# Another order of the pieces on all engines, other PSUM banks, and fillers in other places

### What is the reference?

```python
# block 0: latents x attend to concat(ctx, x); 16 heads of 16
q = latents @ q_w + q_b;  kv = h @ kv_w + kv_b
attn = softmax(mask(q k^T / 16)) @ v @ out_w + out_b + residual
out = gelu(rmsnorm(attn) @ mlp_w1 + mlp_b1) @ mlp_w2 + mlp_b2 + residual
# block 1
xa = layernorm(x);  sx = shift(xa) - xa
xxx = tanh((xa + sx * maa_x) @ maa_w1);  xm = xa + sx * (maa_stack + xxx @ maa_w2)   # five mixes
w = exp(-exp(time_decay + tanh(xw @ td_w1) @ td_w2));  r, k, v = xr @ Wr.T, xk @ Wk.T, xv @ Wv.T;  g = silu(xg @ Wg.T)
for t:  out_t = r_t (u * k_t v_t + s);  s = k_t v_t + w_t * s                        # 8x8 state for each of 32 heads
x1 = x + groupnorm(out) * g @ Wo.T
xc = layernorm(x1);  ...  return x1 + sigmoid(xr2 @ Wfr.T) * (square(relu(xk2 @ Wfk.T)) @ Wfv.T)
```

### Which lines change?

The five strings of order and the table of banks are replaced, and so is the table of fillers: 42 fillers become 33. No piece is added, removed or computed otherwise. Some moves: the 6 fillers ahead of 0:bias3 go, and 0:bias3 goes from behind 0:tr3 to behind 0:tr6; 0:coef, now with 4 fillers, goes ahead of 0:G and 0:vb1; 14 fillers ahead of 1:maa, 1:xp and 1:x4 become 6 ahead of 1:V; on ScalarE 1:sh0 and 0:G go ahead of 0:f4, and 1:row0 and 0:row1 come earlier; on VectorE 1:sx0 and 1:z go ahead of 0:kv3; 0:var1 goes ahead of 1:ga1; near the end 0:relu1 goes ahead of 1:lng1, and 1:row1 behind 1:lnr1.

```diff
--- before.py
+++ after.py
@@ -100,40 +100,40 @@
 BANKS = {
...
-        "td1": 4, "x4": 6, "R": 5, "K": 2, "td2": 6, "G": 0, "b4": 2, "b5": 6, "b6": 7, "b7": 5, "coef": 1, "red": 5, "cen1": 5, "cen2": 6,
...
-        "b5": 2, "b6": 4, "b7": 7, "td1": 4, "td2": 1, "K": 5, "R": 7, "G": 3, "red": 0, "coef": 1, "cen1": 5, "cen2": 3, "gvar1": 1, "gvar2":
...
+        "td1": 7, "x4": 5, "R": 2, "K": 0, "td2": 5, "G": 5, "b4": 6, "b5": 2, "b6": 7, "b7": 4, "coef": 0, "red": 1, "cen1": 1, "cen2": 3,
...
+        "b5": 7, "b6": 4, "b7": 2, "td1": 1, "td2": 6, "K": 6, "R": 4, "G": 5, "red": 6, "coef": 1, "cen1": 2, "cen2": 5, "gvar1": 0, "gvar2":
...
 }
-PE_ORDER = """0:q 0:k0 0:k1 0:sc0 0:v1 0:sc1 0:v0 0:tr1 1:q 0:tr2 0:tr0 0:bias 0:tr3 0:bias3 1:k0 1:k1 0:tr4 0:va0 0:tr6 0:tr5 0:tr7 1:sc0 0:va1 1:v0 0:o 0:bias2
-1:tr0 1:sc1 0:rms 1:tr1 1:v1 0:w0 1:tr2 0:w1 1:tr3 0:w3 1:tr4 1:va0 1:tr5 1:tr6 1:tr7 0:w2 1:va1 0:c0 1:o 0:c1 0:c2 1:rms 0:c3 0:sel 1:w0 0:mean0 1:w1
-1:w2 0:var0 1:c0 1:w3 1:c1 0:maa 1:c2 0:xp 1:c3 0:x4 0:V 1:mean0 0:td1 0:K 1:var0 0:vb0 0:td2 0:R 0:vb1 0:G 0:coef 1:maa 1:xp 1:x4 1:V 1:td1 1:K 1:vb0
-1:td2 0:ga0 1:R 1:vb1 0:ga1 1:G 0:cen2 0:cen1 0:gvar2 1:coef 0:gvar1 1:ga0 0:C2 0:C1 0:O1 0:O2 1:ga1 0:var1 0:var2 1:cen1 1:cen2 1:gvar1 1:gvar2 0:fk1
-0:fr1 0:fk2 0:fv1 1:C1 0:fr2 0:fv2 1:var1 1:C2 1:O2 1:O1 1:var2 1:fr1 1:fk1 1:fk2 1:fv1 1:fr2 1:fv2"""
-ACT_ORDER = """0:qt 0:kt0 0:kt1 0:ex0 0:ex1 0:ex2 0:vv1 0:ex3 0:vv0 0:pt1 0:ex5 0:ex4 0:ex6 0:ex7 0:pt3 1:qt 1:kt1 1:kt0 0:pt5 0:pt7 0:ev0 0:row0 0:ev1 1:ex0 1:ex1
-1:ex2 0:ysq 1:ex3 0:lna 1:ex5 1:ex4 1:pt1 1:vv1 1:ex6 1:vv0 1:pt3 1:ex7 0:ge0 1:pt5 1:ev0 1:pt7 0:ge1 1:ev1 0:ge2 1:ysq 0:ge3 1:lna 1:ge0 0:sq0 0:sel
-1:ge1 0:row1 0:lnr0 0:sh0 1:ge2 1:ge3 0:th 0:V 0:tw 1:sq0 1:lnr0 0:K 0:f0 0:f1 0:f2 0:e1 0:decay 0:R 0:f3 0:f4 0:f5 1:sh0 1:row0 0:G 1:th 0:f6 0:f7
-0:gw 1:V 1:tw 1:K 1:f0 1:f1 1:f2 1:e1 1:decay 1:R 1:f3 1:f4 1:f5 1:f6 1:f7 0:gsq2 1:G 0:lng2 0:gsq1 0:lng1 0:sq2 0:sq1 1:gw 0:lnr1 0:lnr2 1:gsq1
-1:gsq2 1:lng1 1:lng2 0:relu1 0:sg1 1:row1 0:relu2 1:sq1 0:sg2 1:lnr1 1:sq2 1:lnr2 1:sg1 1:relu1 1:relu2 1:sg2"""
-DVE_ORDER = """0:mask 0:mx0 0:mx1 0:mx2 0:mx3 0:in0 0:in1 0:mx4 0:mx5 0:mx6 0:in2 0:in3 0:mx7 0:pt2 0:fold0 0:in4 0:fold5 0:in5 0:in6 0:in7 0:pt0 0:pt4 0:pt6 0:at0
-1:mx0 1:mx1 0:at1 1:mx2 1:mx3 1:in0 1:in1 0:y 0:fold3 1:pt0 0:ysum 1:in2 1:mx4 1:mx5 0:yn 1:mx6 1:in3 1:in4 1:pt2 1:mx7 1:in5 1:in6 1:in7 1:pt4 1:pt6
-0:fold1 0:fold2 1:at0 1:at1 1:y 1:ysum 1:yn 0:x1 0:hm0 0:ct0 0:hv0 0:nm0 0:sx0 0:z 0:fold4 0:tm0 0:tm1 1:x1 0:tm2 1:hm0 0:tm3 1:ct0 0:tm4 1:hv0 1:nm0
-0:kv0 0:kv1 0:kv2 0:st0 0:kv3 0:st2 0:kv4 0:st3 1:sx0 0:gate 1:z 0:st1 0:st4 0:bonus 0:kv5 0:kv6 1:tm0 1:tm1 0:kv7 1:tm2 0:st7 0:st5 1:tm4 1:tm3 0:st6
-1:kv0 1:kv1 1:kv2 1:st1 1:st0 1:st2 1:kv3 0:sum1 1:kv4 0:sum2 1:st3 1:kv5 1:st4 0:gn2 1:st5 1:kv6 0:gn1 1:kv7 0:og2 0:og1 1:st6 1:st7 0:ct2 0:ct1
-1:gate 0:hv1 1:bonus 0:res1 0:hv2 1:sum1 1:sum2 0:nm1 0:sx1 0:xk1 0:nm2 0:xr1 0:sx2 0:xk2 1:gn1 0:xr2 1:og1 1:gn2 0:fin1 1:ct1 1:og2 1:hv1 0:res2
-0:fin2 1:ct2 1:nm1 1:hv2 1:sx1 1:xr1 1:xk1 1:nm2 1:sx2 1:xk2 1:res1 1:xr2 1:res2 1:fin1 1:fin2"""
+PE_ORDER = """0:q 0:k1 0:k0 0:sc0 0:v0 0:v1 0:sc1 0:tr0 0:bias 0:tr1 1:k0 1:q 0:tr2 0:tr3 1:k1 0:tr5 0:tr4 0:va0 0:tr7 0:tr6 0:bias3 0:va1 1:sc0 1:v0 0:o 1:tr0
+0:bias2 1:sc1 0:rms 1:v1 1:tr2 1:tr1 0:w3 1:tr3 0:w0 0:w1 1:va0 1:tr6 1:tr5 1:tr4 1:tr7 0:w2 1:va1 0:c0 1:o 0:c1 0:c2 1:rms 0:c3 1:w0 0:mean0 0:sel
+1:w1 0:var0 1:w3 1:w2 1:c0 0:maa 1:c1 0:xp 1:c2 1:c3 0:V 0:td1 1:mean0 0:x4 0:K 1:var0 0:vb0 0:td2 0:R 0:coef 0:G 0:vb1 1:maa 1:xp 1:V 1:td1 1:x4 1:K
+1:vb0 0:ga0 1:td2 1:R 0:ga1 1:vb1 0:cen2 0:cen1 1:G 0:gvar1 0:gvar2 1:coef 0:C1 0:O2 1:ga0 0:O1 0:var1 0:C2 1:ga1 0:var2 1:cen1 1:cen2 0:fk1 1:gvar2
+1:gvar1 0:fr1 0:fk2 0:fv1 1:C1 0:fr2 1:C2 0:fv2 1:var1 1:O1 1:O2 1:var2 1:fr1 1:fk1 1:fk2 1:fv1 1:fr2 1:fv2"""
+ACT_ORDER = """0:qt 0:row1 0:kt1 0:kt0 0:ex0 0:ex1 0:vv0 0:vv1 0:ex2 0:ex4 0:ex3 0:pt1 0:ex5 0:ex6 0:ex7 0:pt3 1:qt 0:pt5 0:pt7 1:kt0 1:kt1 0:ev0 0:ev1 1:ex0 1:ex1
+1:ex2 0:ysq 1:vv0 1:ex3 0:lna 1:ex4 1:vv1 1:ex5 1:ex6 1:pt1 1:pt3 1:ex7 0:row0 0:ge1 1:pt7 1:pt5 1:ev0 0:ge0 1:ev1 0:ge2 1:ysq 0:ge3 1:lna 1:ge0 0:sq0
+0:lnr0 0:sh0 1:ge1 0:th 0:sel 1:ge2 1:ge3 0:tw 1:row0 0:V 1:sq0 1:lnr0 0:K 0:f0 0:f1 0:f2 0:f3 0:e1 0:decay 0:R 1:sh0 0:G 0:f4 0:f5 0:f6 1:th 1:tw
+0:f7 1:V 0:gw 1:K 1:f0 1:f1 1:f2 1:e1 1:f3 1:decay 1:R 1:f4 1:f5 1:f6 0:gsq2 1:f7 1:G 0:gsq1 0:lng1 0:lng2 0:sq1 0:lnr1 0:sq2 1:gw 0:lnr2 1:gsq2
+1:gsq1 0:relu1 1:lng1 1:lng2 0:sg1 0:relu2 0:sg2 1:sq1 1:lnr1 1:row1 1:sq2 1:lnr2 1:sg1 1:relu1 1:relu2 1:sg2"""
+DVE_ORDER = """0:mask 0:mx0 0:mx1 0:in0 0:in1 0:mx2 0:mx3 0:mx4 0:pt0 0:fold0 0:in2 0:mx5 0:in3 0:mx6 0:in4 0:mx7 0:in5 0:pt2 0:in6 0:in7 0:pt4 0:pt6 0:at0 0:fold5
+1:mx0 0:at1 1:mx1 1:mx2 1:in0 1:mx3 0:y 1:in1 1:pt0 0:ysum 1:in2 0:fold3 1:mx4 1:mx5 1:mx6 0:yn 1:in3 1:in4 1:in5 1:mx7 1:pt2 1:in6 1:in7 1:pt6 1:pt4
+1:at0 1:at1 1:y 1:ysum 0:fold1 1:yn 0:x1 0:hm0 0:fold2 0:ct0 0:hv0 0:nm0 0:fold4 0:sx0 0:z 0:tm0 0:tm1 0:tm2 1:x1 1:hm0 0:tm3 1:ct0 0:tm4 1:hv0 1:nm0
+0:kv0 0:kv1 0:kv2 0:st1 0:st2 1:sx0 0:st0 1:z 0:kv3 0:gate 0:st3 0:bonus 0:kv4 0:kv5 0:kv6 1:tm0 1:tm1 0:st4 1:tm2 1:tm3 0:st5 0:kv7 1:tm4 0:st6 0:st7
+1:kv0 1:kv1 1:kv2 1:kv3 1:st2 1:st0 0:sum1 0:sum2 1:st1 1:kv4 1:kv5 1:st3 1:st4 1:kv6 0:gn1 0:gn2 1:kv7 0:og1 0:og2 1:st5 0:ct1 1:st6 0:hv1 1:st7
+1:gate 0:ct2 1:bonus 0:nm1 0:hv2 0:sx1 1:sum1 1:sum2 0:xk1 0:nm2 0:xr1 0:sx2 1:gn1 0:xk2 0:xr2 1:og1 0:res1 1:gn2 1:og2 1:ct1 0:fin1 1:hv1 0:res2
+0:fin2 1:ct2 1:nm1 1:hv2 1:sx1 1:xr1 1:xk1 1:nm2 1:sx2 1:xk2 1:xr2 1:res1 1:res2 1:fin1 1:fin2"""
 POOL_ORDER = """0:pn0 0:pn1 0:pn2 0:pn3 0:pn4 0:pn5 0:pn6 0:pn7 1:pn0 1:pn1 1:pn2 1:pn3 1:pn4 1:pn5 1:pn6 1:pn7 0:xm0 0:xm1 0:xm2 0:xm3 0:xm4 0:rk 0:rs0 0:rs1 0:rs2
-0:rs3 1:xm0 1:xm1 1:xm2 0:rs4 0:rs5 1:xm3 1:xm4 0:rs6 0:rs7 1:rk 1:rs0 1:rs1 1:rs2 1:rs3 1:rs4 1:rs5 1:rs6 1:rs7"""
-SP_ORDER = """0:h 0:mask 0:loadx 0:loadv 0:s0 0:loado 0:loadc 1:s0 1:h 0:row0 0:loadw 0:loadf 1:row0 0:loadm 0:loadr 0:row1 1:row1 0:store1 0:store2 1:store1
+0:rs3 1:xm0 1:xm1 1:xm2 1:xm3 0:rs4 1:xm4 0:rs5 0:rs6 0:rs7 1:rk 1:rs0 1:rs1 1:rs2 1:rs3 1:rs4 1:rs5 1:rs6 1:rs7"""
+SP_ORDER = """0:h 0:loadx 0:s0 0:row1 0:mask 0:loadv 0:loadc 0:loado 1:h 0:loadr 0:loadw 1:s0 0:loadf 1:row1 0:row0 1:row0 0:loadm 0:store1 0:store2 1:store1
 1:store2"""
-WARM = {(0, "q"): 17, (0, "k0"): 1, (0, "bias3"): 6, (1, "maa"): 7, (1, "xp"): 3, (1, "x4"): 4, (1, "coef"): 3, (0, "C2"): 1}
+WARM = {(0, "q"): 17, (0, "k1"): 1, (1, "tr0"): 1, (0, "coef"): 4, (1, "V"): 6, (0, "gvar1"): 2, (0, "C1"): 1, (1, "cen1"): 1}
```

### Where does the old version spend its time?

How to read it: one execution, slowest core, us unless ns; L and a number is a source line. 1 busy time by engine, 2 the same in 40 slices (tenths; PEclk the granted TensorE clock), 3 DMA queues, 4 the chain that set the end, 5 groups by cost and what they waited for, 6 DMA issues and landing times.

```text
span 156.3 us, 2964 instructions; the slowest of 8 cores (155.4 to 156.3 us)
## 1 busy us (share of the span) xinstructions
PE 143.9 (92%) x1062; PEld 106.5 (68%) x1062; DVE 96.8 (62%) x212; ACT 96.6 (62%) x295; POOL 51.9 (33%) x53
## 2 busy tenths in 40 slices
PE   7997899999999999999999998869989798999890
PEld 2454687488888878788868756436645465699790
DVE  0011757247843533341619779999899999988952
ACT  3062999958999934948920686251341826899660
POOL 2000462702537200000006906099989826000000
PEclk9999999999999999999999999999999999999999
DMA  3899930005870000000000000000000000001102
GB/s 127 214 272 311 338 130 0 0 4 156 160 271 0 0 4 2 0 0 5 0 0 0 0 0 4 0 0 0 0 0 2 4 2 0 2 4 34 34 0 67
DMA packets 4726, 8.40 MB, mean 54 GB/s; under 512 B 1316, under 2 KB 3300, under 8 KB 4584
## 3 DMA queue, kind: packets, MB, share of 16 engines
q1 hardware_dynamic: 4168, 7.69, 16.2%
q10 hardware_dynamic: 544, 0.52, 1.3%
HBM read 7.69 MB, written 0.52 MB: 53 GB/s over the span
## 4 chain that ended last, share of the span: by engine, by line
PE 72%; ACT 10%; DVE 9%; issue 6%; POOL 1%; POOLq 1%; DVEq 0%; ACTq 0%
PE psum L445 23%; PE psum L563 9%; PE psum L455 6%; PE psum L524 5%; PE psum L470 4%; PE psum L477 4%; PE psum L510 3%; PE psum L646 3%; PE psum L536 3%; DVE st L1104 2%; PE psum L450 2%; PE psum L655 2%; ACT L724 2%; PE psum L594 1%; PE psum L582 1%
## 5 line engine op out<-in xcount | busy, mean ns | idle before, releaser
L1165 POOL TENSOR_TENSOR probs<-probs,rsum 128x512 f32<-128x512 f32 x16 | 16.5, 1041 | 34.3 <-DVE rsum L976 34.3
L757 ACT ACTIVATE probs<-psum,neg_max 128x128 f32<-128x128 f32 x64 | 22.8, 434 | 2.1 <-DVE neg_max L971 2.1
L1194 POOL TENSOR_TENSOR rs<-st,rr 128x512 f32<-128x512 f32 x16 | 20.0, 1274 | 8.7 <-DVE st L1104 8.2
L1175 POOL TENSOR_TENSOR xm<-tmp,xs 128x512 f32<-128x512 f32 x10 | 11.9, 1210 | 31.6 <-DVE tmp L1085 31.1
L1104 DVE TENSOR_TENSOR_SCAN st<-decay,psum 128x512 f32<-128x512 f32 x16 | 18.9, 1206 | 0.0
L757 ACT ACTIVATION_READ_ACCUMULATOR probs<-psum,neg_max 128x1 f32 x64 | 17.0, 274 | 0.0
L445 PE MATMUL psum<-xm,w_sb 128*128 128x256 f32 x64 | 16.0, 392 | 0.0
L455 PE MATMUL psum<-ones_bf 128*128 128x512 bf16 x42 | 12.9, 450 | 3.2 <-issue 1.3
L563 PE MATMUL psum<-hid,w_sb 128*128 128x256 f32 x64 | 15.3, 384 | 0.0
L445 PE MATMUL psum<-y,w_sb 128*128 128x256 f32 x64 | 15.1, 381 | 0.0
L445 PEld LDWEIGHTS psum<-xm,w_sb 128*128 128x128 f32 x64 | 11.5, 189 | 4.4 <-issue 1.9
(11 more groups left out here) (136 smaller groups left out, 263.7 us busy)
## 6 DMA issues: line engine op xcount, KB each, us to landing
w_sb<-W SPq DMA_DIRECT2D x1, 1504.0 KB, 9.7
w_sb<-W SPq DMA_DIRECT2D x1, 1280.0 KB, 10.1
h_sb<-hT SPq DMA_DIRECT2D x2, 512.0 KB, 7.4
w_sb<-W SPq DMA_DIRECT2D x1, 1024.0 KB, 12.4
w_sb<-W SPq DMA_DIRECT2D x1, 768.0 KB, 13.5
w_sb<-W ACTq DMA_DIRECT2D x2, 256.0 KB, 6.3
maa_sb<-MAA SPq DMA_DIRECT2D x1, 512.0 KB, 3.4
out<-x SPq DMA_DIRECT2D x4, 128.0 KB, 2.1
```

What stands on the lines that cost most here:

```text
L757: last = fn(probs[:, u % PROBS, n, :], bank(g, f"s{u}")[:, n * P:(n + 1) * P], ACT.Exp, bias=neg_max[:, u % PROBS, n:n + 1], accum_out=sum ...
L1165: tt(probs[:, u % PROBS, :, :], probs[:, u % PROBS, :, :], rsum[:, u % PROBS, :].unsqueeze(2).broadcast_to([P, 4, KEYS]), ALU.mult).then_i ...
L1175: tt(xm[:, k % XM, :, :].rearrange("p h (b s) -> p (h b) s", b=GB), tmp[:, k % TMP, :, :].rearrange("p h (b s) -> p (h b) s", b=GB), xs[0] ...
L1194: tt(rs[:, (RH * g + n) % RS, :], st[:, n % STATES, :], flat(rr[g]), ALU.mult).then_inc(rs_made.sem, 1)
```

### What were the times without the change?

| | before |
|---|---|
| times of three runs, us | 158.4, 179.59, 179.89 (median 179.59) |
| profiled execution, us | 158.15 |
| its span, us | 156.3 (155.4 to 156.3 over the cores) |
| TensorE matmul busy | 143.9 us, 92% |
| VectorE busy | 96.8 us, 62% |
| ScalarE busy | 96.6 us, 62% |
| GpSimd busy | 51.9 us, 33% |
| granted TensorE clock, mean | 1.000 on core 0, 0.996 at the least |
| chain that ended last | PE 72%, ACT 10%, DVE 9%, issue 6% |

### What did the forecast say?

Bound by TensorE until 93.65 us, VectorE to 131.5 us, then a chain of short pieces across engines; 0.6 + 1.0 + 0.9 = 2.5 us off 158.15 gives 155.6 us, range 152.5 to 159.5 us.

### Faster or slower?

Run time went up by 0.65%.

The changed kernel took 159.53 us (median of five executions; 159.34 us the lowest) against 158.45 us (158.34 us the lowest). The ratio is 1.0065, with a 95% interval of 1.0051 to 1.0079: slower by 0.65%, where 2.5 us less had been forecast.

What follows compares the result with a forecast made beforehand.

Steps and rivals of the forecast that it cites:

- The clock was named as a way to lose: Where TensorE waits: fewer fillers could let the granted clock, 1.00 in the rows, fall; no size or separate chance given.
- First term: Before 93.65 us, TensorE busy: six fillers costing 1.29 us go; 0.6 us gain counted, as transposes then wait for ScalarE's exponentials.
- Second term: Middle: group 1's shift and z ahead of group 0's remaining states bring the mixes forward; gain of 1.0 us.
- Third term: Near the end: relu1 (0.53 us) moves into a wait, row1 (0.37 us) leaves the variance's path; some 0.9 us together.
- The strongest other side: 0:vb1 behind coef and G: second four states some 4 us later, time 160 to 162 us; no separate chance given.

### Why was the prediction wrong?

The main cause of the outcome is TensorE's clock. The prediction forecast 155.6 us, in a range of 152.5 to 159.5 us, and the time was 159.53 us, 0.65% above the kernel before. On 13 of 32 cores the granted clock fell, from 1.00 to 0.5 at about 104 us, and the slowest core of the profiled execution, on which it fell, lost 1.6 us by it: six fillers took 2.53 instead of 1.46 us, and the projection behind them 2.34 instead of 1.77 us. With five fillers put back ahead of group 1's second mixing step (1:xp) and all else as changed, the clock held on every undisturbed core and the kernel took 158.48 us, ratio to before 1.0004. The kernel before with its 14 fillers of the middle replaced by these six, and its order kept, took 162.37 us in its one undisturbed execution, and the clock fell on every core.

Where the time went at full clock is read from four starts on the chain of core 0, whose clock held in all of these kernels (us):

| kernel | R's copy | 1:K's projection | last gather (1:ga1) | last addition |
|---|---|---|---|---|
| before | 93.65 | 109.46 | 131.57 | 153.38 |
| changed | 93.20 | 109.41 | 132.11 | 153.27 |
| changed, five fillers back ahead of 1:xp | 93.30 | 109.51 | 132.21 | 153.37 |
| changed, 1:z ahead of 0:st0 | 93.07 | 108.88 | 131.58 | 152.75 |
| changed, both | 92.59 | 108.57 | 131.27 | 152.44 |

- **The clock was named as a way to lose, and not priced: this step failed, and it decided the outcome.** The prediction counted 0.6 us gained for fillers taken from a busy TensorE, and left "fewer fillers could let the clock fall" without a time or a place. The place could be seen in the diff: the fillers ahead of 1:xp stood in a wait, and the new ones ahead of 1:V write into the bank that 1:V itself waits for, so they start only when the wait is over. The rows show the two levels, 0.50 and 1.00, and fillers of 0.42 and 0.215 us. The Trainium skill, page "TensorE: Matmul & The Clock Gate", section "What's actually happening", says that the gate has two states alone, half and full rate; the trace agrees.
- **First term, six fillers taken from a busy TensorE: about right on core 0, in part by luck.** 0.6 us was forecast of their 1.29 us, since transposes would wait for exponentials. R's copy starts 0.45 us earlier (93.20 for 93.65 us), and the chain after does run through ScalarE's exponentials from 25.8 to 28.5 us. But the cores of one execution differ by more than this: the start of that copy goes from 92.66 to 93.67 us before and from 92.55 to 93.72 us after, 0.28 us earlier in the mean of eight, and on the latest core not earlier at all.
- **Second term, 1.0 us gained in the middle by 1:z (group 1's input of the mixes) coming sooner: this step failed too, also at full clock.** From R's copy to the last gather core 0 took 38.91 us, where it was 37.92 us: 0.99 us more instead of 1.0 us less. 1:z did start 2.57 us sooner (96.95 for 99.52 us), but 1:K's projection started at 109.41 us, as before (109.46 us). Of the 0.99 us, 0.40 us is lost by then and 0.59 us behind it.
  - Up to 1:K: 1:z was moved beside GpSimd's first multiplication, and its second instruction took 1.48 us instead of 0.48 us. With 1:z put ahead of the scan 0:st0, so that it ran before that multiplication, the pair took 0.88 us for 1.87 us, and R's copy to 1:K's projection took 15.81 us, exactly as before, so the wait accounts for these 0.40 us. With the five fillers back as well, 0.23 us came back. The Trainium skill, page "SBUF — State Buffer", section "Who interferes with whom", says that a VectorE instruction with two inputs in SBUF contends with a GpSimd instruction that reads SBUF, and that the order of issue decides who waits. z reads sx and xs, both in SBUF. The trace agrees: z's first instruction, issued before the multiplication, took 0.46 us, and the second, issued behind it, 1.48 us. The multiplication ran from 97.11 us for 1.43 us (median of the 16 alike: 1.27 us), and z ended 0.27 us behind it.
  - Even without that wait nothing was gained by the earlier z. The prediction had itself said that VectorE is full there (13.93 of 14.40 us) and gets nothing less to do; that moving a piece forward in the string of a full engine only moves others back is the likely reason, argued and not shown. GpSimd, said to be close behind, was so only in the first part: 13.78 of 14.40 us, then 11.92 of 15.50 us.
  - Behind 1:K: every kernel with the new order took 22.70 us to the last gather, whatever the fillers and z, and the kernel before 22.11 us. What in the new order costs these 0.59 us stays open.
- **Third term, 0.9 us at the end: 0.65 us in size.** From 1:ga1 to the last addition it took 21.16 us, where it was 21.81 us. The moves forecast did happen: relu1 moved into the wait between the square and the group norm's root (135.88 for 137.10 us) and row1 behind the first root (144.23 us). No run took them back alone.
- **The strongest other side, 0:vb1 coming some 4 us later, did not decide.** It did come later (98.05 for 94.39 us on core 0), but VectorE had other pieces meanwhile: it was busy in all of the 6.80 us from 93.2 to 100 us.
- At full clock the three terms sum to 0.45 - 0.99 + 0.65 = 0.11 us gained, which is what core 0 shows (153.27 for 153.38 us at the last addition). The 1.1 us by which the kernel is slower is the fallen clock on top. It is less than the 1.6 us that a fallen core lost, as the cores that fell were the early ones: their R copy started at 92.55 to 93.06 us, that of the other four at 93.16 to 93.72 us.

### What carries over to other kernels?

Judge a filler by the wait it stands in, not by its count: look up which bank or buffer it needs, for one that waits for what the next piece waits for fills nothing. In a stretch where an engine was 97% busy, an earlier place in its string gained nothing here, and it cost 0.4 us as the piece then ran beside a GpSimd instruction that reads the same memory. Look at every core's clock and span before the engines of one: here the answer stood in the view by core.

### What did the runs show of the hardware?

- The same program with the same waits (1.05 and 1.41 us on core 0, 1.06 and 1.41 us on core 5) kept the clock on one core and lost it on another of the same execution. In both profiled executions with fallen cores beside held ones, the fallen ones were those that came to the stretch first: R's copy started at 92.55 to 93.06 us against 93.16 to 93.72 us on the others, and with 1:z ahead of 0:st0 at 92.25 to 92.51 us against 93.07 to 93.35 us. Why that matters was not found. The shares were 13 of 32 cores with both gaps, 23 of 80 with the first one at 0.67 us, and 0 of 82 with the first one filled; cores as early as 92.46 us held there.
- Fillers behind the wait did not prevent the fall, but made it shorter and rarer: on the slowest core it lasted about 3.5 us with six of them (an estimate from the granted clocks) and 10 us without, and the kernel was 2.7 us faster with them (159.52 for 162.19 us), although they do no work of use.
- One VectorE instruction of 0.48 us took 1.48 us beside a GpSimd multiplication, and the multiplication 1.43 us for 1.27 us. The scans beside the same multiplications (one input in SBUF, one in PSUM) kept their 1.21 us.
